# In the first step, the second tile's probabilities are turned by VectorE and DMAs instead of TensorE, and the second output projection goes last

## The edit

In the first step TensorE no longer transposes the second tile, and ScalarE no longer copies it. VectorE transposes its two halves into the rows of the first tile's probabilities, behind a wait for TensorE's transposes of that tile. SyncE writes them to DRAM between the loads of small weight parts 8 and 9, and reads them back behind the load of part 9. The second attention product waits for these reads and stands behind qk5 instead of ahead of it; the second output projection stands last, behind qk6 and qk7. The banks of qk5 and qk6 are exchanged, and the counts that the loop and the last step wait for are shifted.

```diff
-FIRST_BANK = {..., "o0": 0, "qk5": 1, "qk6": 2, "o1": 1, "qk7": 2}
+FIRST_BANK = {..., "o0": 0, "qk5": 2, "qk6": 1, "o1": 1, "qk7": 2}
...
-    return n if this.before == 0 else 4 + n
+    return n if this.before == 0 else 2 + n
...
# SyncE, ahead of the loop
-            for i in range(6, SMALL):
+            for i in range(6, 9):
+                load_small(i)
+            write_turned(1, -1)
+            load_small(9)
+            read_turned(1, 16, Turn(1, 0))
+            for i in range(10, SMALL):
                 load_small(i)
...
# TensorE, first step
                 project_qk(3, nxt, FIRST_BANK)
-                transpose_probs(1, 0, this)
                 project_qk(4, nxt, FIRST_BANK)
-                transpose_probs(1, 1, this)
                 split(OUT_PARTS)
                 project_out(0, this, FIRST_BANK)
-                attend(1, this)
                 project_qk(5, nxt, FIRST_BANK)
+                attend(1, this, 64)
                 project_qk(6, nxt, FIRST_BANK)
+                project_qk(7, nxt, FIRST_BANK)
                 project_out(1, this, FIRST_BANK)
-                project_qk(7, nxt, FIRST_BANK)
...
# ScalarE, first step
                 take_qk(3, nxt, FIRST_BANK)
-                take_pt(1, 0, this)
                 split_high(V_PARTS + 7)
                 take_qk(4, nxt, FIRST_BANK)
-                take_pt(1, 1, this)
                 split_high(V_PARTS + 8)
                 split_high(V_PARTS + 9)
+                take_qk(5, nxt, FIRST_BANK)
                 for b in range(2):
                     att_high(1, b, this)
-                take_qk(5, nxt, FIRST_BANK)
+                take_qk(6, nxt, FIRST_BANK)
                 split_high(V_PARTS + 10)
                 split_high(V_PARTS + 11)
-                take_qk(6, nxt, FIRST_BANK)
                 take_qk(7, nxt, FIRST_BANK)
...
# VectorE, first step
                 split_low(V_PARTS + 5)
+
+                dve.wait_ge(pt_done, 2)
+                for half in range(2):
+                    turn_probs(1, half, this)
                 for b in range(2):
                     att_low(0, b, this)
                 split_low(V_PARTS + 6)
```

More of the change, by code:

```diff
@@ L37 @@
 EARLY_BANK.update({"ln1t0": 1, "ln1t1": 0, "qk6": 1, "qk7": 2})
-FIRST_BANK = {"v0": 0, "v1": 1, "v2": 2, "v3": 0, "qk0": 1, "qk1": 2, "qk2": 0, "qk3": 1, "qk4": 2, "o0": 0, "qk5": 1,
-              "qk6": 2, "o1": 1, "qk7": 2}
+FIRST_BANK = {"v0": 0, "v1": 1, "v2": 2, "v3": 0, "qk0": 1, "qk1": 2, "qk2": 0, "qk3": 1, "qk4": 2, "o0": 0, "qk5": 2,
+              "qk6": 1, "o1": 1, "qk7": 2}
 END_BANK = {"ln2t": 1, "ff1_0": 2, "ff1_1": 0, "ff1_2": 1, "ff1_3": 2, "ff2_0": 0, "ff2_1": 1}
@@ L296, in write_turned @@
             def write_turned(t, turned_before):
-                sp.wait_ge(turned_made, sp.snap(turned_before + t + 1))
+                sp.wait_ge(turned_made, turned_before + t + 1 if isinstance(turned_before, int) else sp.snap(turned_before + t + 1))
                 sp.dma_start(turned_rows[t], turned[t]).then_inc(written[t], 16)
@@ L302, in read_turned @@
                 sp.wait_ge(written[t], stores)
-                sp.wait_ge(av_done[t], this.before)
+                hold(sp, av_done[t], this.before)
                 for f in range(P // BLOCK):
@@ L351, in step @@
                 if has_next:
-                    turned_before, stores = sp.snap(s * 2 - 2), sp.snap(s * 16)
+                    turned_before, stores = sp.snap(s * 2 - 1), [sp.snap(s * 16), sp.snap(s * 16 + 16)]
                     for t in range(TILES):
                         write_turned(t, turned_before)
-                        read_turned(t, stores, this)
+                        read_turned(t, stores[t], this)
                     sort_features(this.made, sp.snap(s * 64 + 64))
@@ L553, in first_step @@
                 project_qk(3, nxt, FIRST_BANK)
-                transpose_probs(1, 0, this)
                 project_qk(4, nxt, FIRST_BANK)
-                transpose_probs(1, 1, this)
                 split(OUT_PARTS)
                 project_out(0, this, FIRST_BANK)
-                attend(1, this)
                 project_qk(5, nxt, FIRST_BANK)
+                attend(1, this, 64)
                 project_qk(6, nxt, FIRST_BANK)
+                project_qk(7, nxt, FIRST_BANK)
                 project_out(1, this, FIRST_BANK)
-                project_qk(7, nxt, FIRST_BANK)
             def step(s):
                 prev, this, nxt = turns(pe, s)
-                sent = pe.snap(s * 64)
+                sent = [pe.snap(s * 64), pe.snap(s * 64 + 64)]
                 left_by_step(prev, this)
@@ L582, in step @@
                 for t in range(TILES):
-                    attend(t, this, sent)
+                    attend(t, this, sent[t])
                 project_qk(6, nxt)
@@ L664, in _ @@
             split(ALL_PARTS)
-            pe.wait_ge(pt_made, 4)
+            pe.wait_ge(pt_made, 2)
             with pe.Fori(1, STEPS - 1) as s:
```

## What the kernel has to compute

```python
mod = jax.nn.silu(c) @ W_mod + b_mod
sh_msa, sc_msa, g_msa, sh_mlp, sc_mlp, g_mlp = jnp.split(mod, 6, axis=-1)
x = x + g_msa * _attention(_modulate(_layernorm(x), sh_msa, sc_msa), W_qkv, W_out, b_out)
x = x + g_mlp * _ff(_modulate(_layernorm(x), sh_mlp, sc_mlp), W1, b1, W2, b2)
# _attention: 16 heads of 64, softmax over the 64 keys of a batch, output projection with bias
# _ff: 256 -> 1024, exact gelu, -> 256
```

## The kernel as it stood

| | before |
|---|---|
| median of three runs | 661.88 us (661.82 to 661.93) |
| profiled execution, its own time | 661.22 us |
| its span | 659.4 us |
| TensorE matmul busy | 647.0 us, 98% |
| VectorE busy | 458.4 us, 70% |
| ScalarE busy | 309.7 us, 47% |
| GpSimd busy | 244.3 us, 37% |
| DMA queue q1, share of 16 engines | 34.8% |
| chain that ended last, TensorE's share | 94% |

### One profiled run, no edit

The page is one execution under the profiler, slowest core; times in us unless marked ns, Lnnn a source line. Parts: engine busy times, 40 slices in busy tenths (PEclk is TensorE's granted clock), DMA queues, the critical chain, the costliest instruction groups (busy, mean ns, idle before and its releaser), DMA issues.

```text
span 659.4 us, 20554 instructions
## 1 busy us (share of the span) xinstructions
PE 647.0 (98%) x8462; PEld 615.7 (93%) x8462; DVE 458.4 (70%) x896; ACT 309.7 (47%) x553; POOL 244.3 (37%) x325
## 2 busy tenths in 40 slices
PE   5999999999999999999999999999999999999997
PEld 5889999999999999999999999999999999999797
DVE  5685957849487593957849486684957759496775
ACT  3575626436363444616435362544626345462542
POOL 1224334333442534334334432533344344433431
PEclk9999999999999999999999999999999999999999
DMA  8544142432414234151433414234241433424101
GB/s 271 167 129 127 50 113 80 143 95 95 111 64 124 83 127 111 67 137 35 143 95 108 101 69 129 71 132 106 95 112 53 126 91 126 97 74 131 50 2 49
DMA packets 98850, 67.46 MB, mean 102 GB/s; under 512 B 55056, under 2 KB 93392, under 8 KB 98832
## 3 DMA queue, kind: packets, MB, share of 16 engines
q1 hardware_dynamic: 98832, 67.21, 34.8%
HBM read 44.25 MB, written 22.94 MB: 102 GB/s over the span
## 4 chain that ended last, share of the span: by engine, by line
PE 94%; DVE 2%; ACT 1%; DMA 1%; POOL 1%; SPq 1%; issue 0%; DVEq 0%; POOLq 0%
PE dense L387 81%; PE scores L387 5%; PE att L387 4%; PE probs_t_ps L387 2%; PE dense L429 2%; DMA qk<-in_L_cond_W_mod_dram 1%; PE probs_t_ps L472 0%; DVE probs L870 0%; ACT probs_t L716 0%; DVE h_lo L937 0%; DVE row_max L865 0%; ACT gelu L708 0%; SPq L318 0%; POOL x L1245 0%; POOL o_buf L1243 0%
## 5 line engine op out<-in xcount | busy, mean ns | idle before, releaser
L387 PE MATMUL dense<-h_hi,wqkv_hi 128*128 128x256 f32 x512 | 148.7, 290 | 0.0
L387 PE MATMUL dense<-h_hi,wqkv_lo 128*128 128x256 f32 x512 | 145.2, 284 | 0.0
L387 PE MATMUL dense<-h_lo,wqkv_hi 128*128 128x256 f32 x512 | 145.2, 284 | 0.0
L673 ACT ACTIVATE qk<-dense 128x512 f32<-128x512 f32 x128 | 75.7, 592 | 122.0 <-PE dense L387 119.0
L387 PEld LDWEIGHTS dense<-h_hi,wqkv_hi 128*128 128x128 f32 x512 | 98.5, 192 | 2.0 <-issue 0.8
L387 PEld LDWEIGHTS dense<-h_lo,wqkv_hi 128*128 128x128 f32 x512 | 98.6, 192 | 0.0
L387 PEld LDWEIGHTS dense<-h_hi,wqkv_lo 128*128 128x128 f32 x512 | 98.4, 192 | 0.0
L1229 POOL TENSOR_TENSOR probs<-probs,row_inv 128x512 f32<-128x512 f32 x64 | 74.9, 1189 | 59.0 <-DVE row_inv L878 59.0
L387 PE MATMUL dense<-w_hi,g_hi 128*128 128x256 f32 x256 | 74.0, 289 | 0.0
L387 PE MATMUL dense<-h_hi,w_hi 128*128 128x256 f32 x256 | 72.8, 284 | 0.3 <-DVE h_lo L937 0.2
L387 PE MATMUL dense<-wout_hi,att_hi 128*128 128x256 f32 x256 | 72.6, 284 | 0.0
(11 more groups left out here) (116 smaller groups left out, 1612.3 us busy)
## 6 DMA issues: line engine op xcount, KB each, us to landing
probs_t<-turned_rows SPq DMA_DIRECT2D x112, 128.0 KB, 2.8
gate<-gate_rows SPq DMA_DIRECT2D x64, 128.0 KB, 3.1
turned_rows<-xn SPq DMA_DIRECT2D x14, 512.0 KB, 2.6
turned_rows<-probs SPq DMA_DIRECT2D x14, 512.0 KB, 2.7
x_ln<-in_x_dram SPq DMA_DIRECT2D x18, 256.0 KB, 3.0
x_res<-in_x_dram SPq DMA_DIRECT2D x16, 256.0 KB, 2.7
features<-x_ln SPq DMA_DIRECT2D x60, 64.0 KB, 1.8
h<-features SPq DMA_DIRECT2D x60, 64.0 KB, 2.5
```

The costliest lines, as they stand in the source:

```text
L387: return nc.tensor.matmul(ps, a, b, start=start, stop=stop)
L673: nc.scalar.activation(dst, src, ACT.Copy).then_inc(made, 1)
```

## Timing with the edit

The kernel needs nearly the same time, 0.42% more.

The changed kernel takes 664.75 us (median of six runs, 663.5 to 665.38) against 661.92 us for the kernel before (median of six, 661.82 to 662.13): 1.0042 times as long, 95% interval 1.0032 to 1.0052. It is 2.8 us slower. Its profiled execution took 664.87 us, with a span of 663.1 us.

The account below looks back on a forecast made before the run. TensorE, busy 98% of the span, was taken as the bound: 0.88 us of transposes saved, less a new wait of about 0.63 us, leaves some 0.25; 661.88 - 0.25 is about 661.6 us, range 660.9 to 662.8.

Parts of the forecast that it names:

- only the first step's length changes: Whole kernel: only first-step terms were summed, giving a gain of some 0.25 us; no change in the loop was counted.
- 0.88 us of transposes leave TensorE: First step, TensorE: two groups of four second-tile transposes, 0.44 us each, go; 0.88 us is the whole possible gain.
- the forecast 52.92 us: First step: when TensorE is ready for the second attention product, 52.36 - 0.88 + 1.44 us.
- The chain of normalisation, transpose, write and reads: First step: normalisation ends 46.01 us, write issued 46.7, reads start 49.45, last read begins 50.75, tile whole about 53.55.
- a read lands 2.8 us after its issue: First step, four reads of the second tile: the last, issued at 50.75 us, lands at about 53.55 us.
- the forecast 0.63: First step, before the second attention product: TensorE waits about 0.63 us for the reads, leaving some 0.25 of 0.88 us.
- The strongest way to a slower time: First step: write and reads share queues with weight loads, 1.4 us more each; wait 3.4 us, total 664.4; slower chance 0.06.
- the moved second output projection costs nothing: First step, TensorE: moving the second output projection changes no amount of work.
- no second wait follows: After the second attention product: two projection units (2.9 us) cover copy and split, the loop's first value unit the last bias.

## Review

### Why the prediction was wrong

The prediction was 661.6 us, in a range of 660.9 to 662.8 us, with 0.92 for a change within 0.2%. Measured were 664.75 us, 0.42% more than before. The main cause of the slowdown lies in the loop, which the prediction didn't price at all: a second register that TensorE computes in each of the 14 steps costs about 1.4 of the 2.8 us.

**That only the first step's length changes: wrong, and the largest error.** The sum held the first step's terms alone and put the loop at nothing without a reason, though the change's own description says that the counts which the loop waits for are shifted. Since four reads now happen ahead of the loop, the second tile's count runs 64 ahead of the first's, and the loop's code became

```python
sent = [pe.snap(s * 64), pe.snap(s * 64 + 64)]   # was: sent = pe.snap(s * 64)
attend(t, this, sent[t])                         # was: attend(t, this, sent)
```

In the built program TensorE computes this second register directly in front of the second attention product, in every one of the 14 loop steps. The product then takes 1.05 us instead of 0.95, and the step 39.43 us instead of 39.33: 14 x 0.10 = 1.4 us. It was shown both ways. The old kernel with that register alone took 663.25 us against 662.09 (1.0018 times, 1.0009 to 1.0027), with 39.43 us a step. The changed kernel whose four early reads count on a semaphore of their own, so that one register serves both products, had its steps back at 39.33 us but for two and was 1.0017 times the old one (1.0008 to 1.0025), where the changed kernel itself is 1.0042 times (1.0032 to 1.0052). Whether another instruction in the same place would cost as much, no run shows.

**That 0.88 us of transposes leave TensorE: right.** With the transposes gone TensorE was ready for the second attention product at 54.19 us in the profiled execution of the changed kernel. There its first scores had begun 1.26 us later than in that of the kernel before, ahead of anything that was changed; the forecast 52.92 us plus those 1.26 is 54.18.

**The chain of normalisation, transpose, write and reads: right up to the last link.** Forecast and measured, with the same 1.26 us added: the normalisation's end 47.27 and 47.27 us, the reads' start 50.71 and 50.73, the last read's issue 52.01 and 52.05.

**That a read lands 2.8 us after its issue: the term of the first step that was mis-sized.** The figure is the loop's median, where no weights are loaded. Here the last read took 3.61 us. TensorE waited 1.61 us instead of the forecast 0.63, so the first step lost 1.61 - 0.88 = 0.73 us instead of gaining 0.25; between the two steps' scores 0.80 us were measured. With one register in the loop and all remaining weight loads held back until the reads had landed, the last read took 2.84 us and TensorE waited 0.83 us; with the load issued 0.93 us ahead of the reads left there and only those behind them held back, the read took 3.44 us. So the load ahead of the reads makes most of the difference, as far as one trace of each can tell: with the traffic unchanged the last read took 3.61, 3.67 and 4.74 us in three kernels. The time itself didn't fall with the loads held back (663.67 us, 1.0022 times the old kernel, against 1.0017 times with one register alone), since TensorE then stood 1.21 us at the end of the first step for the weights. The Trainium skill (Trainium Kernel Development and Optimization, Key Constraints) states that DMAs issued from the SyncE, ScalarE and GpSimd queues all run on the same 16 DMA engines and interleave. The 2.84 and 3.61 us agree with sharing, but here SyncE issued both the load and the reads, so no run shows the part on several queues.

**The strongest way to a slower time: right in kind, wrong in size.** It named the weight loads beside the write and the reads, and 664.4 us. The write took 2.67 us, no longer than the 2.74 of the loop, and only the reads slowed, by 0.8 us. That the total came near 664.4 us is luck, since half of the 2.8 us is the loop's.

**That the moved second output projection costs nothing, and that no second wait follows: right.** With the new order alone and the transposes left on TensorE the kernel took 662.10 us against 662.09 (1.0000 times, 0.9991 to 1.0009). From the second attention product to the end of the first loop step's attention products, the trace of the changed kernel shows no further wait of TensorE for another engine.

**What is left over.** 1.4 us of the loop and 0.8 us of the first step make 2.2 of the 2.8 us. The rest is not settled, but one source of scatter is seen. In the profiled pair 1.26 us arise before the first scores, mostly since TensorE's matmuls went from starts 0.21 us apart to 0.12 us apart at about 20.5 us instead of 17.8. This late change of spacing comes without the change too: it began at 20.1 us with the order alone changed, at 19.8 with the register alone, and between 18.0 and 20.0 in four other variants of the changed kernel. The kernel before spread from 661.26 to 662.89 us over 35 runs, while its first six runs lay within 0.3 us of each other. A pause of about 0.2 us in the scores of the first loop step came in four of the eight traces: in the changed kernel, in the old kernel with the register alone, and in two of the four kernels with one register. It hangs neither on the register nor on the change alone, and its cause stays open.

### What to carry to other kernels

When a change shifts a semaphore's count, look at what the loop now has to compute to wait for it: a register worked out right in front of a run of short matmuls cost 0.10 us per iteration here, 1.4 us in all, where the whole edit could win 0.88. Let the extra events count on a semaphore of their own, so that the loop's count stays as it was. And take a DMA's landing time from a stretch with the same traffic: the same read took 2.84 us with no weight load in the way and 3.61 us with them, and the 0.77 us between are more than the 0.25 us that the sum left as gain.

### What the runs showed of the hardware

The start of TensorE's closer spacing moved between 17.8 and 20.5 us over eight traces, with the same program ahead of it: starts 0.21 us apart before it, 0.12 us behind it, 256 columns each. TensorE was busy without a gap from 14 to 22 us in all eight. The profile's row for the granted clock reads 1.00 from 16 to 22 us in the kernel before and the changed one alike, so it doesn't show the two levels here; the spacing does. If one column takes one cycle, which is assumed here, 256 columns in 0.213 us are 1.2 GHz, the lower level, and in 0.12 us 2.1 GHz, nearest to the upper level of 2.4 GHz. The Trainium skill (TensorE: Matmul & The Clock Gate, Part 1: The HAM clock gate) states that this point varies from run to run of one kernel. The eight traces, 17.8 to 20.5 us, are of eight kernels with the same start, so they agree in that it varies; two traces of one kernel are not among the runs.

The second register's computation on TensorE isn't counted as busy, and no wait shows it. It was seen only as 64 short matmuls taking 1.05 us instead of 0.95.
